# Dense scores from row tiles that pass through DRAM, and gathered rows written transposed and summed in one instruction, in a one-core transformer tower

## The edit

Dense scores. ACT and DVE write the three parts and the `stairT` rows of a token tile into one staging tile `stage`. SP writes it to DRAM (`split`) in two DMAs, at the stages `cat` and `idx0` of `top`. For each pair of chunks SP reads back a tile of 128 rows by 512 tokens (`load_tile`, two DMAs of 64 rows): in its lower half 16 rows of the one half-key in each of the four kinds (three parts, stair), in its upper half 16 rows of the other half-key. Five tiles (`TILES`) are in a ring, asked for three pairs (`AHEAD`) before use. With all parts beside each other on the partitions, one product with a new `spread` sums them; a second with other columns of `spread` gives the stair. The chunks of a head now cover 8 x 16 pairs each, so the table's rows come in another order (`dense`, made on the host). `spread` is loaded and cast instead of built from the identity.

Gathered rows. ACT writes the scaled row s of item G not in place but into `turned`, with the 16 rows' elements side by side (step 16). DVE sums over the last axis in one reduction, in beat 4. There are two `turned` buffers, for which ACT waits; POOL's slot is free once ACT has scaled (`scaled`).

`TOP_TO` moves from 0.96 to 0.93: the stages of `top` are spread over a slightly shorter part of each body.

```diff
+TURNED = 2
+TILES = 5
+AHEAD = 3
...
-TOP_TO = 0.96
+TOP_TO = 0.93
...
-        spread = sb("spread", [P, NCHUNK, P], BF16)
+        spread = sb("spread", [P, 4, P], BF16)
...
-        stairT = [sb(f"stairT{i}", [P, DH, T], BF16) for i in range(2)]
-        parts = [[sb(f"part{i}_{j}", [P, DH, T], BF16) for j in range(3)] for i in range(2)]
+        stage = sb("stage", [P, 4, DH, P], BF16)
+        tile = sb("tile", [P, TILES, T], BF16)
...
+        w["spread"] = prob[:, 0, 0, :]
...
+        turned = sb("turned", [P, TURNED, 2 * D, TOPK])
...
+        split = nc.dram_tensor("split", (2, 4, DH, P, T), BF16, kind="Internal").ap()
...
             def top(b):
-                for _ in range(NT * len(TOP)):
-                    yield 0
+                for t in range(NT):
+                    s, k, here = Steps(TOP), b * NT + t, slice(t * P, (t + 1) * P)
+                    yield from s.to("cat")
+                    sp.wait_ge(parts_ready, k + 1)
+                    sp.dma_start(split[b % 2, 0:3, :, :, here].rearrange("s h p n -> p (s h) n"),
+                                 stage[:, 0:3, :, :].rearrange("p s h n -> p (s h) n")).then_inc(parts_out, 16)
+                    yield from s.to("idx0")
+                    at.wait_free(sp, "top", b, t, "stair", DH - 1)
+                    sp.dma_start(split[b % 2, 3, :, :, here].rearrange("h p n -> p h n"), stage[:, 3, :, :]).then_inc(stairs_out, 16)
+                    yield from s.end()
+
+            def load_tile(u):
+
+                b, hd, q = u // (CHUNKS // 2), u % (CHUNKS // 2) // (NCHUNK // 2), u % (NCHUNK // 2)
+                if u % (CHUNKS // 2) == 0:
+                    sp.wait_ge(parts_out, 16 * NT * (b + 1))
+                    sp.wait_ge(stairs_out, 16 * NT * (b + 1))
+                if u >= TILES:
+                    at.wait_full(sp, "D", 2 * (u - TILES) + 1)
+                for lo, row in ((0, q % 4 * 16), (NK, NK + q // 4 * 16)):
+                    sp.dma_start(tile[lo:lo + NK, u % TILES, :], split[b % 2, :, hd, row:row + 16, :]).then_inc(tile_in[u % TILES], 16)
...
-                             d["table"][row:row + GROUP * P, :].rearrange("(k p) n -> p k n", p=P)).then_inc(blocks_in[k % RING], 16)
+                             d["dense"][row:row + GROUP * P, :].rearrange("(k p) n -> p k n", p=P)).then_inc(blocks_in[k % RING], 16)
...
             def dense():
                 for k in range(RING):
                     load_rows(k)
+                for u in range(AHEAD):
+                    load_tile(u)
                 for n in range(NB * CHUNKS + 4):
+                    if n % 2 == 0 and n // 2 + AHEAD < NB * CHUNKS // 2:
+                        load_tile(n // 2 + AHEAD)
...
-                            sp.wait_ge(slot_free, G + 1)
+                            sp.wait_ge(summed, G + 1)
...
                 if G >= SLOTS:
-                    pool.wait_ge(slot_free, G - SLOTS + 1)
+                    pool.wait_ge(scaled, G - SLOTS + 1)
...
             def dense():
                 for n in range(NB * CHUNKS + 4):
-                    b, hd, m = n // CHUNKS, n % CHUNKS // NCHUNK, n % NCHUNK
                     if n < NB * CHUNKS:
-                        if n % CHUNKS == 0:
-                            pe.wait_ge(parts_ready, (b + 1) * NT)
-                            at.wait_free(pe, "top", b, NT - 1, "stair", DH - 1)
+                        u = n // 2
+                        if n % 2 == 0:
+                            pe.wait_ge(tile_in[u % TILES], 32 * (u // TILES + 1))
                         at.wait_room(pe, "L", n)
-                        for i in range(3):
-                            last = mm(at.bank("L", n)[:, :], spread[:, m, :], parts[b % 2][i][:, hd, :], start=(i == 0), stop=(i == 2))
-                        last.then_inc(at.full("L", n), 1)
+                        mm(at.bank("L", n)[:, :], spread[:, n % 2, :], tile[:, u % TILES, :], start=True, stop=True).then_inc(at.full("L", n), 1)
...
-                        mm(at.bank("D", n)[:, :], spread[:, m, :], stairT[b % 2][:, hd, :], start=True, stop=True).then_inc(at.full("D", n), 1)
+                        mm(at.bank("D", n)[:, :], spread[:, 2 + n % 2, :], tile[:, n // 2 % TILES, :], start=True, stop=True).then_inc(at.full("D", n), 1)
...
                     yield from s.to("next_b")
                     at.wait_free(act, *key, "log")
-                    fn(parts[b % 2][0][:, :, here], rest[:, :, :], ACT.Copy).then_inc(high_done, 1)
+                    if k:
+                        act.wait_ge(parts_out, 16 * k)
+                    fn(stage[:, 0, :, :], rest[:, :, :], ACT.Copy).then_inc(high_done, 1)
...
-                    for stage, hd in STAIR_AT.items():
-                        yield from s.to(stage)
-                        copy((*key, "stair", hd), stairT[b % 2][:, hd, here], at.bank(*key, "stair", hd)[:, 0:P])
+                    for name, hd in STAIR_AT.items():
+                        yield from s.to(name)
+                        if k:
+                            act.wait_ge(stairs_out, 16 * k)
+                        copy((*key, "stair", hd), stage[:, 3, hd, :], at.bank(*key, "stair", hd)[:, 0:P])
...
                             act.wait_ge(rows_in[G % SLOTS], (G // SLOTS + 1) * 16 * TOPK)
+                            if G >= TURNED:
+                                act.wait_ge(summed, G - TURNED + 1)
                         if k < 4:
                             for s in range(4 * k, 4 * k + 4):
-                                last = fn(rows[:, G % SLOTS, s, :], rows[:, G % SLOTS, s, :], ACT.Copy,
+                                last = fn(turned[:, G % TURNED, :, s], rows[:, G % SLOTS, s, :], ACT.Copy,
                                           scale=wgt[b % 2][:, t, h * TOPK + s:h * TOPK + s + 1])
                         if k == 3:
...
             def gather():
                 for G in range(NB * ITEMS):
-                    r = rows[:, G % SLOTS, :, :]
                     for k in range(BEATS):
                         if k == 4:
                             dve.wait_ge(scaled, G + 1)
-                            n = mark(V.tensor_tensor(r[:, 0:8, :], r[:, 0:8, :], r[:, 8:16, :], ALU.add))
-                        if k == 5:
-                            wait(n)
-                            done(V.tensor_tensor(r[:, 0:4, :], r[:, 0:4, :], r[:, 4:8, :], ALU.add))
-                            done(V.tensor_tensor(r[:, 0:2, :], r[:, 0:2, :], r[:, 2:4, :], ALU.add))
                             if G >= OUTS:
                                 dve.wait_ge(kvo_out[G % OUTS], 16 * (G // OUTS))
-                            V.tensor_tensor(kvo[:, G % OUTS, :], r[:, 0, :], r[:, 1, :], ALU.add).then_inc(slot_free, 1)
+                            V.tensor_reduce(kvo[:, G % OUTS, :], turned[:, G % TURNED, :, :], AX.X, ALU.add).then_inc(summed, 1)
                         yield 0
 
             dve.wait_ge(weights_in, NW)
@@ -1160,9 +1188,7 @@
             mark(V.tensor_copy(key_at[:, :, :], over(w["iota"][:, :], TOPK)))
...
-            wide_spread = spread[:, :, :].rearrange("p m (j i) -> p (m j) i", i=NK)
-            mark(V.tensor_copy(wide_spread[0:NK, :, :], w["ident"][0:NK, 0:NK].unsqueeze(1).to_broadcast([NK, NK, NK])))
-            n = mark(V.tensor_copy(wide_spread[NK:P, :, :], over(w["ident"][NK:P, NK:P], NK)))
+            n = mark(V.tensor_copy(spread[:, :, :].rearrange("p k n -> p (k n)"), w["spread"]))
...
+    spread = np.zeros((2, 4, 16, 2, 2, 16, 8), f)
+    for u in range(2):
+        for n in range(16):
+            if n // 8 == u:
+                spread[0, 0:3, n, 0, u, :, n % 8] = 1
+                spread[0, 3, n, 1, u, :, n % 8] = 1
+            spread[1, 0:3, n, 0, u, n, :] = 1
+            spread[1, 3, n, 1, u, n, :] = 1
+    table = np.concatenate([a["L0_ffn_keys_table"], a["L0_ffn_values_table"]], axis=1)
+    dense = table[:DH * NK * NK].reshape(DH, 4, 16, 4, 2, 8, 2 * D).transpose(0, 1, 3, 4, 2, 5, 6).reshape(DH * NK * NK, 2 * D)
...
```

22 lines of the change are left out of this document (12 added, 10 removed).

## The computation

```python
q   = (x @ Wq_pk).reshape(b, n, P, HEADS, DIM_KEY).transpose(2, 0, 1, 3, 4)
sim = jnp.einsum('pbnhd,pkhd->pbnhk', q, pk_keys)       # 2 x 64 scores a head
scores, idx = jax.lax.top_k(sim, 16)                    # best 16 of either half
index = (idx[0][..., :, None] + 64 * idx[1][..., None, :]).reshape(b, n, HEADS, 256)
score = (scores[0][..., :, None] + scores[1][..., None, :]).reshape(b, n, HEADS, 256)
final_scores, pk_idx = jax.lax.top_k(score, 16)         # best 16 of the 256 sums
final_indices = jnp.take_along_axis(index, pk_idx, axis=-1)
w   = jax.nn.softmax(final_scores, axis=-1)
k   = jnp.einsum('bnhk,bnhkd->bnhd', w, keys_table[ind])    # ind: final_indices + 4096 * head
v   = jnp.einsum('bnhk,bnhkd->bnhd', w, values_table[ind])
out = causal_attention(q2, k, v) @ Wo                   # 8 heads of 64, over 512 tokens
```

## Baseline

| | us |
|---|---|
| median of 3 runs (lowest to highest) | 3324.53 (3320.04 to 3324.68) |
| the profiled execution | 3319.47 |
| its span | 3317.7 |
| busy: PE, DVE, ACT, POOL | 2733.2, 2677.2, 1960.0, 2202.4 |
| mean granted clock of TensorE | 0.937 of full speed |

### Its profile

One profiled execution on the slowest core, in us unless ns is written; L12 is line 12 of the kernel. 1 busy time (PEld: TensorE's weight loads), 2 busy tenths in 40 slices (PEclk: granted clock), 3 DMA queues, 4 the chain that ended last, 5 costly groups with the idle time before them and its releaser, 6 DMA issues.

```text
span 3317.7 us, 47056 instructions
## 1 busy us (share of the span) xinstructions
PE 2733.2 (82%) x12666; PEld 1382.0 (42%) x12896; DVE 2677.2 (81%) x9697; ACT 1960.0 (59%) x5153; POOL 2202.4 (66%) x2084
## 2 busy tenths in 40 slices
PE   4443588888978988899978988899978988889997
PEld 2322233344444444344443444344434444444444
DVE  3797689988889888989889888888889898974432
ACT  2233355566656766566755676567755666667654
POOL 0177777777777776677767776677767777777200
PEclk7655889999999999999999999999999999999998
DMA  2011322232332332223222332223322333233210
GB/s 60 22 47 48 87 74 80 80 93 78 84 86 75 94 89 75 81 83 90 81 85 77 89 89 74 78 79 98 83 71 72 85 92 85 80 95 94 61 39 24
DMA packets 304007, 253.48 MB, mean 76 GB/s; under 512 B 113728, under 2 KB 265984, under 8 KB 303744
## 3 DMA queue, kind: packets, MB, share of 16 engines
q0 software_dynamic: 66560, 136.45, 15.1%
q1 hardware_dynamic: 235840, 113.30, 12.1%
q10 hardware_dynamic: 1344, 0.72, 0.1%
HBM read 232.47 MB, written 17.83 MB: 75 GB/s over the span
## 4 chain that ended last, share of the span: by engine, by line
DVE 42%; PE 38%; issue 9%; POOL 5%; ACT 4%; DMA 1%; SPq 0%; DVEq 0%; ACTq 0%; another core or an unknown queue 0%; POOLq 0%
PE acc L654 12%; PE L L644 10%; DVE dprob L1137 9%; POOL rows L447 5%; DVE bestf L1117 3%; PE X L457 3%; DVE hot L1112 3%; DVE hots L1106 3%; PE L L658 3%; PE S L464 2%; DVE besti L1006 2%; DVE rows L1147 2%; PE X L615 2%; DVE hot L1116 2%; DVE rows L1150 2%
## 5 line engine op out<-in xcount | busy, mean ns | idle before, releaser
L447 POOL DMA_INDIRECT rows<-in_table,idx x2048 | 2171.2, 1060 | 849.9 <-issue 609.3
L654 PE MATMUL acc<-dprob,block_rows 128*128 128x512 f32 x2048 | 1071.1, 605 | 31.5 <-issue 29.3
L644 PE MATMUL L<-part,spread 128*128 128x512 bf16 x2905 | 816.4, 387 | 216.1 <-DVE dprob L1137 203.6
L1137 DVE SCALAR_TENSOR_TENSOR dprob<-L,dprob 128x512 f32<-128x512 f32 x1024 | 700.5, 684 | 301.3 <-PE L L658 187.7
L823 ACT ACTIVATE dprob<-L 128x512 f32<-128x512 f32 x1024 | 609.9, 596 | 529.8 <-PE L L644 503.3
L845 ACT ACTIVATE rows<-rows,wgt 128x128 f32<-128x128 f32 x2048 | 648.5, 393 | 88.7 <-DMA rows<-in_table,idx 88.6
L644 PEld LDWEIGHTS L<-part,spread 128*128 128x128 bf16 x3072 | 263.0, 99 | 588.4 <-DVE dprob L1137 341.9
L654 PEld LDWEIGHTS acc<-dprob,block_rows 128*128 128x128 f32 x2048 | 394.0, 194 | 193.2 <-issue 50.0
L658 PE MATMUL L<-stairT,spread 128*128 128x512 bf16 x961 | 368.9, 384 | 15.3 <-ACT dprob L823 15.3
L681 ACT ACTIVATE wide<-X 128x512 f32<-128x512 f32 (+3 forms) x352 | 163.4, 465 | 147.7 <-PE X L457 119.3
L631 PE MATMUL X<-ident,hots 128*128 128x128 bf16 x2048 | 161.4, 236 | 73.9 <-DVE hots L1108 73.6
(11 more groups left out here) (147 smaller groups left out, 3126.0 us busy)
## 6 DMA issues: line engine op xcount, KB each, us to landing
block_rows<-in_table SPq DMA_DIRECT2D x256, 256.0 KB
rows<-in_table,idx POOLq DMA_INDIRECT x2048
kvp<-kept SPq DMA_DIRECT2D x32, 512.0 KB
rel<-in_rel SPq DMA_DIRECT2D x8, 1024.0 KB, 5.9
kept<-kvo SPq DMA_DIRECT2D x128, 64.0 KB
kept<-dkv SPq DMA_DIRECT2D x64, 128.0 KB, 2.6
adj<-in_adj SPq DMA_DIRECT2D x8, 256.0 KB, 2.9
out<-gate SPq DMA_DIRECT2D x8, 128.0 KB, 2.0
```

The lines of the kernel that those rows point to most:

```text
L447: pool.indirect_dma_start(rows[:, G % SLOTS, s, :], None, d["table"], bass.IndirectOffsetOnAxis(idx[b % 2][:, t, k:k + 1], 0)).then_inc(ro ...
L644: last = mm(at.bank("L", n)[:, :], spread[:, m, :], parts[b % 2][i][:, hd, :], start=(i == 0), stop=(i == 2))
L654: mm(acc[:, :], block_rows[:, k % RING, j, :], dprob[v % 3][:, :], start=(v % NCHUNK == 0), stop=(v % NCHUNK == NCHUNK - 1)).then_inc(bloc ...
L1137: V.scalar_tensor_tensor(mine[:, :], at.bank("D", v)[:, :], float(TOPK) + 0.5, mine[:, :], ALU.is_gt, ALU.mult).then_inc(at.free("D", v), 1)
```

## Measured

Change in run time: -3.3%.

The changed kernel took 3212.1 us (median of 4 runs, 3208.0 to 3217.4), the kernel before on the same chip 3322.9 us (4 runs, 3320.0 to 3324.7): a ratio of 0.967 (95% interval 0.965 to 0.968), 111 us faster. The prediction was 3152 with a range of 3070 to 3290. The direction and the range held; the time came out 60 us above the forecast, so a little under two thirds of the forecast gain (111 of 172 us) arrived.

A forecast was written before the change was run, and what follows sets the result against it. POOL was taken to become the longest: prologue 354, gathers 2563, embeddings 30, slot waits 20, last item 5, rest of body 7 137 and tail 41 made 3150 us, 3152 with span overhead; range 3070 to 3290.

The forecast's parts named there:

- TensorE's two products: Dense scores on PE: two of three products per chunk go, 0.43 us a chunk, 55 us a body, 444 us in all.
- rival 3: PE's granted clock falls to 0.80 and slow stretches stall DVE: middle bodies about 365 us, 3240 in all; chance 0.06.
- VectorE's one reduction: Sum of weighted rows on DVE: one 2.29 us reduction replaces four adds, saving 5 us a body, 41 in all, hidden.
- Tiles through DRAM: SP's staged writes and 1024 tile loads: hidden, 0 us, except some 4 us for the first tiles; about 7% DMA traffic.
- Rival 4: Tiles come late, PE waits at the head of each pair, 0.5 us on the mean: 3280 us; chance 0.05.
- ScalarE's strided writes: ScalarE's scaled rows written with a step of 16 elements: 0 extra taken; 0.05 us each, 13 us a body, also hidden.
- Rival 5: Strided writes double each scaling's 0.393 us and make ScalarE the bound: bodies of 390 us, 3380 in all; chance 0.05.
- Gathers: POOL's mean gather falls from 1.06 to 1.04 us; the adds lengthen a gather by at most 0.016 us.
- The sum goes by POOL, since it becomes the longest: Whole kernel timed by POOL's gathers, 1913 x (1.04 + 0.30) = 2563 us, plus other terms: 3150; middle bodies about 353 us.
- The check by VectorE: Bodies 0 to 6 lose 35 us and a quarter to half of DVE's 322 us idle: 3087 to 3168 in all.
- rival 1: The loop keeps 46 us of DVE idle time per middle body; only 35 + 35 us go: 3250; chance 0.22.
- work moved, not added: Top-k stages in each body end at 0.93, not 0.96, leaving room for the parts to leave; no time was added.

The follow-up runs named there:

- half sum: Against the changed kernel, VectorE's reduction sums 8 of the 16 scaled rows, the rest left out: 3120.8 us, 0.939 of the kernel before.
- strided read: Against the changed kernel, `turned` is laid out row by row: ScalarE writes dense, VectorE's reduction reads with a step of 128 elements; 3373.7 us, 1.015.
- dense part alone: Against the changed kernel, rows are scaled in place, four adds return and the last frees the slot: 3240.8 us, 0.976; at `TOP_TO` 0.96, 3225.9 us, 0.970.

## Review

### Why the prediction came out as it did

**TensorE's two products: right in body 7, TensorE's load too low.** 0.217 us each and 35 us of body 7 were forecast; body 7 lost 36.7, and over the kernel the two products are worth 133 us (126 at 0.96). TensorE's busy time is 2408 us and not near 2300, in a middle body 296 and not 278: the mean accumulating product takes 634 ns where it took 605, at a granted clock of 0.93 in place of 0.98 in a middle body. That is rival 3 in a mild form; its clock of 0.80 did not come.

**VectorE's one reduction: right in size, wrong in what hides it.** 2.277 us for the forecast 2.29, and 42 us less busy time for the forecast 41. It was called hidden behind POOL. In bodies 1 to 5 it did come to nothing at 0.93, but at 0.96 they are 18 us shorter for its 20, with the same work on POOL (346 us in middle body 3). Nor does POOL hide larger steps of VectorE: with 17 us a body less in the half sum bodies 1 to 6 became that much shorter, and with 22 more in the strided read middle body 3 became 24 longer (396.0 us). Why the first 4 us a body were lost at 0.93 stays open; the strided writes of ScalarE come with them.

**Tiles through DRAM: right, as far as waits go.** Of PE's waits for a tile the list of waits has one of 9.7 us (10.0 on the weight side), at the first tile; forecast 4. Rival 4 is out. Its 1024 loads are also not free of charge to SyncE (an issue took 0.51 us at the median, not 0.37), but no engine is seen to wait for that. Its queue's share of the DMA engines' time went from 12.1 to 21.7%, 9.6 more for the forecast 7. Whether the tiles cost nothing else is not shown. The kernel before at 0.93 took 3369, and the new one with three products and without the gather part would take 3345 + 29 = 3374; at 0.96 the same sum is 3296 + 56 = 3352 against 3325. The parts do not add well enough to tell the tiles' price; by these two sums it is 5 or 27 us.

**ScalarE's strided writes: put too low, and not the bound.** 0.10 us more each, where 0 was taken and 0.05 was the nearest row's. Rival 5, with 0.39 us more, is out: ScalarE is busy 242 us of a middle body. That the 0.10 us are wholly hidden is not shown (the dense part alone has bodies 1 to 5 shorter by 8 us, with dense writes). The Trainium skill, "SBUF — State Buffer", Door 1, speaks of accesses that cross from one 16 byte line to the next paying at each crossing. Both runs agree in direction: the strided write costs 0.10 us of 0.40 and the strided read of the reduction 1.36 us on 2.28; neither doubles its instruction.

**Gathers: right in the mean, the adds' part too low.** 1.031 us on the mean for 1.04. "At most 0.016 us" was given to the adds. The dense-only kernel, with the adds back, has 1.060, so 0.029 more, but the mean moves with the order too: the kernel before has 1.060 at 0.96 and 1.044 at 0.93. Body 7, where no top-k work runs, is cleaner: 0.944 with the reduction and 0.974 with the adds, so some 0.03. The Trainium skill's statement in "GPSIMD Engine Reference", that VectorE instructions with two SBUF inputs contend with GpSimd, agrees with that in direction; the gathers' other excess over 0.944 is there without the adds, so it is from work that stays.

**"The sum goes by POOL, since it becomes the longest": wrong, and the step that failed.** POOL's own work in a middle body was sized well (346.5 us), but it is a floor, not the length. VectorE's 328 us are a floor as well, and middle bodies have 42 to 44 us of its idle time on top, in a static order in which some slices are full for it and others empty. So middle bodies are 369 to 372 us and not 353. Fewer gathers left them as they are, a lighter sum shortened them: they do not go by POOL. POOL's slot waits, of which the sum kept 20 us in all, came to 119; the earlier release that was to remove them did not (128 before). "The forecast is wrong if POOL has over 20 us a body in waits": it has 25.8. The check by VectorE was the right sum to lead with, though it took a quarter to a half of its idle time for gone, with no row behind these shares. Measured at one and the same `TOP_TO`, 70 to 78 of 322 to 368 us went, a little under a quarter; the check with a quarter gone is 3168 us and the kernel at 0.96 took 3170. By the signs it named, rival 1 is what happened in the changed kernel: 43.8 us of idle time in middle body 3, and a POOL that waits for slots. But part of that idle time is `TOP_TO`'s; at 0.96 it is 34 to 38. Its 3250 lies 38 us above the result, the forecast 60 below it.

**`TOP_TO` "work moved, not added": priced at nothing, measured at 42 to 44 us.** This is the mis-sized term. The same edit, tried in either kernel, costs more than the gathered-rows part saves beside it (29). Without it the result is 3170, 18 us over the forecast. That nearness is in part luck: in that kernel too POOL waits for slots (19.4 us in body 3, 74.5 over the kernel) and a middle body is 362 to 365 us, 9 to 12 more than forecast.

**The result in parts**, each by the ratios to the kernel before on the same chip: 3323 (before) + 44 (`TOP_TO` 0.93) - 125 (dense part) - 30 (gathered rows) = 3212.

**Still open:** why the gathered-rows part is worth 56 us at 0.96 and 29 at 0.93. The difference is in bodies 1 to 5, 18 us gained against 8 lost. In the runs, the slot waits for the last add at 0.96 are 61.5 us in the dense-only kernel and 74.5 after the last scaling in the other, so it is not earlier slots that give it. And why an earlier `front` costs 59 us.

### What to carry to other kernels

When several engines each fill 80 to 90% of a body in one static order, the fullest one's work is a floor and not the length: take most of the idle time of the pacing engine as staying (here over three quarters did), unless a row shows which wait goes and that nothing is queued right behind it. A knob that only moves stages is an edit with a price; look at busy time per slice of the body for the engine that paces, and ask whether the move takes work out of full slices or puts it in. Where a strided access can be put on either of two engines, measure both sides: here a step of 64 bytes in ScalarE's write added 55 us of busy time to an engine with room, and one of 512 bytes in VectorE's read added 174 us to an engine without, and the kernel with the second was 162 us slower. And a part's worth depends on what lies beside it: the gathered rows were worth 29 us at one `TOP_TO` and 56 at another.

### What the runs showed of the hardware

- A ScalarE scaling of 128x128 float32 took 0.496 us when it wrote with a step of 64 bytes and 0.396 us when dense.
- A VectorE reduction of 2048 float32 elements took 2.277 us read densely and 3.638 us with a step of 512 bytes between neighbours; of 1024, at 8 neighbours in each 16, 1.212 us.
- An indirect gather took 1.031 us on the mean with the one reduction beside it and 1.060 with the four adds of two inputs; in body 7 0.944 and 0.974.
- TensorE's granted clock in a middle body was 0.98 with 333 us busy in 379, and 0.93 with 296 in 372; with three products again it was 0.98 at `TOP_TO` 0.96 (334 us busy in 378).
